# Expert rows added to the output by accumulating scatters in expert order, in place of two half buffers that are loaded and added at the end

## The edit

A job's scatter adds its rows directly to `out` in memory. For that, `x_all` of the first 13 tiles is stored to `out` in four parts as soon as its tiles are finished, and job 0's scatter waits for these stores. A token has one row from each of two experts, so scatters of different experts can meet in a row and those of one expert cannot. GpSimd therefore waits for the landing of scatter j-3 always, and for that of j-1 or j-2 where that one belongs to an earlier expert. VectorE works out which these are, and packs two bits for each job into integer words; GpSimd reads the words, and shifts and masks them to the number that each wait asks for. Three small transfers give the landing counters a start above zero (`PRIMED`). Rows that a job does not own are added to one of the last three tiles of `out`, which the dense results then overwrite: the store of each of those tiles waits for the last scatter on its counter. `halves`, its loads and the adds are gone, as are the column of `slots` and the VectorE step that told lower from higher. Dense products 8 to 11 move in between the jobs.

```diff
-ROW = D + 2
+ROW = D + 1
+PUTS = 3
+PRIMED = 16
...
-        DENSE_AFTER_JOB = {10: 4, 16: 5, 22: 6, 28: 7}
+        DENSE_AFTER_JOB = {9: 4, 12: 5, 15: 6, 18: 7, 21: 8, 24: 9, 27: 10, 30: 11}
...
-        SUM_PARTS = [slice(0, 4), slice(4, 8), slice(8, 11), slice(11, NS)]
+        STORE_PARTS = [slice(0, 4), slice(4, 8), slice(8, 12), slice(12, NS)]
+
+        def landed(j):
+
+            return f"put{j % PUTS}", PRIMED + 16 * (j // PUTS + 1)
...
-                at_least(act, f"put{j % RING}", 16 * (j // RING))
+                if j >= RING:
+                    at_least(act, *landed(j - RING))
                 act.activation(jout[j % RING][:], JOB_BANK[j % 2][:, 0:O], ACT.Relu, scale=0.5).then_inc(m["jrelu_done"], 1)
...
+            def of_earlier_expert(j, back):
+
+                q = (j + PACK - FIRST_PACK) // PACK
+                last = FIRST_PACK - 1 + PACK * q
+                return (words[q] >> (2 * (last - j) + back - 1)) & 16
+
+            def prime(r):
+
+                pool.dma_start(primer.ap()[r:r + 1, :], token[0:1, :]).then_inc(m[f"put{r}"], 16)
+
             def job(j):
+                if j == 0:
+                    pool.wait_ge(m["sum_stored"], 16 * len(STORE_PARTS))
                 pool.wait_ge(m["jidx_done"], j + 1)
                 pool.wait_ge(m["jrelu_done"], j + 1)
-                pool.indirect_dma_start(halves.ap(), bass.IndirectOffsetOnAxis(jidx[j % RING][:, 0:1], 0), jout[j % RING][:], None,
-                                        bounds_check=2 * NS * P - 1, oob_is_err=False).then_inc(m[f"put{j % RING}"], 16)
+                if j >= PUTS:
+                    at_least(pool, *landed(j - PUTS))
+                for back in range(min(PUTS - 1, j), 0, -1):
+                    at_least(pool, f"put{(j - back) % PUTS}",
+                             of_earlier_expert(j, back) + PRIMED + 16 * ((j - back) // PUTS))
+                    pool.sem_inc(m["waits_passed"], 1)
+                pool.indirect_dma_start(out.rearrange("t p d -> (t p) d"), bass.IndirectOffsetOnAxis(jidx[j % RING][:, 0:1], 0),
+                                        jout[j % RING][:], None, bounds_check=TILES * P - 1, oob_is_err=True, compute_op=ALU.add
+                                        ).then_inc(m[f"put{j % PUTS}"], 16)
...
             def prepare(j):
...
-                dve.tensor_scalar(is_high[j % RING][:], wanted[j % RING][:, D + 1:ROW], job_region[:, j:j + 1], float(NS * P),
-                                  ALU.is_lt, ALU.mult).then_inc(m["is_high_done"], 1)
+                if j >= RING:
+                    at_least(dve, *landed(j - RING))
+                trash = token[:, NS + j % PUTS:NS + j % PUTS + 1]
+                dve.scalar_tensor_tensor(out=jidx[j % RING][:], in0=wanted[j % RING][:, D:D + 1], scalar=job_drop[:, j:j + 1],
+                                         in1=trash, op0=ALU.max, op1=ALU.min).then_inc(m["jidx_done"], 1)
...
-            def add_halves(n):
-                ts = SUM_PARTS[n]
-                for h in range(2):
-                    dve.wait_ge(m[f"ld_half{2 * n + h}"], 16)
-                    at_least(dve, "half_added", 2 * n + h)
-                    dve.tensor_tensor(x_all[:, ts, :], x_all[:, ts, :], half[h][:, ts, :], ALU.add).then_inc(m["half_added"], 1)
...
                 sp.wait_ge(S("ld_bias"), 32)
+                for ts in STORE_PARTS:
+                    sp.wait_ge(m["x2_done"], ts.stop)
+                    sp.dma_start(out[ts].rearrange("t p d -> p t d"), x_all[:, ts, :]).then_inc(m["sum_stored"], 16)
...
+                for r in range(PUTS):
+                    sp.wait_ge(m["acc_step"], sum_steps(r + 1, 0))
+                    at_least(sp, *landed(max(range(r, NJ, PUTS))))
+                    sp.dma_start(out[NS + r], acc[r][:]).then_inc(m["dense_stored"], 16)
+                sp.wait_ge(m["dense_stored"], 16 * PUTS)
+                sp.wait_ge(m["sum_stored"], 16 * len(STORE_PARTS))
```

More of the change, by code:

```diff
@@ L55 @@
 CAP = NS * P
-ROW = D + 2
+ROW = D + 1
 NJ = TPB * NS + NE - 1
 NOWHERE = 8192.0
+PUTS = 3
+PRIMED = 16
+PACK = 12
+WORDS = -(-NJ // PACK)
+FIRST_PACK = NJ - PACK * (WORDS - 1)
 RANKS = D + 2 * NE
@@ L71, in kernel_program @@
         slots = nc.dram_tensor("slots", (NE * CAP, ROW), F32)
-        halves = nc.dram_tensor("halves", (2 * NS * P, D), F32)
+        primer = nc.dram_tensor("primer", (PUTS, TILES), F32)
         psum = ctx.enter_context(nc.psum_tensor("psum", [P, 8 * 512], F32))
@@ L103, in kernel_program @@
         pad_row = sb("pad_row", [P, ROW])
+        pack_step = sb("pack_step", [P, NJ])
         flag = sb("flag", [1, 1], I32)
@@ L197, in kernel_program @@
         general_mem.close()
-        late_mem = ExitStack()
-        half = [late_mem.enter_context(nc.sbuf_tensor(f"half{i}", [P, NS, D], F32)) for i in range(2)]
-        late_mem.close()
         q_sb = [sb(f"q_sb{i}", [P, HG, P]) for i in range(2)]
@@ L228, in kernel_program @@
         jidx = [sb(f"jidx{i}", [P, 1], I32) for i in range(RING)]
-        is_high = [sb(f"is_high{i}", [P, 1]) for i in range(RING)]
         counts, blocks, blocks_to = sb("counts", [P, NE]), sb("blocks", [P, NE]), sb("blocks_to", [P, NE])
@@ L234, in kernel_program @@
         job_expert, job_skip, job_last = sb("job_expert", [P, NJ]), sb("job_skip", [P, NJ]), sb("job_last", [P, NJ])
-        job_region, job_seen, job_drop = sb("job_region", [P, NJ]), sb("job_seen", [P, NJ]), sb("job_drop", [P, NJ])
+        job_seen, job_drop = sb("job_seen", [P, NJ]), sb("job_drop", [P, NJ])
+        after_one, after_two, packed = sb("after_one", [P, NJ]), sb("after_two", [P, NJ]), sb("packed", [P, NJ])
+        after_words = sb("after_words", [P, WORDS], I32)
         job_row, job_cols = sb("job_row", [P, NJ], I32), sb("job_cols", [P, NJ], I32)
@@ L261, in kernel_program @@
                  "chosen", "rank_done", "place_step", "placed", "token_set", "sent0", "sent1", "table_step", "table_done",
-                 *(f"ld_job{i}" for i in range(RING)), *(f"put{i}" for i in range(RING)), "jT_done", "jx_hi_done", "jx_lo_done", "jidx_done", "is_high_done",
-                 "je_done", "jrelu_done", "half_added", "sum_stored",
-                 *(f"ld_half{i}" for i in range(8))]
+                 *(f"ld_job{i}" for i in range(RING)), *(f"put{i}" for i in range(PUTS)), "jT_done", "jx_hi_done", "jx_lo_done", "jidx_done", "words_done",
+                 "je_done", "jrelu_done", "sum_stored"]
         m = {n: sem(n) for n in names}
@@ L536, in constants @@
             pool.memset(pad_row[:, D:ROW], NOWHERE).then_inc(S("pad_set"), 1)
+            pool.memset(pack_step[:], float(1 << 2)).then_inc(S("pack_set"), 1)
+            pool.wait_ge(S("pack_set"), 1)
+            pool.memset(pack_step[:, FIRST_PACK::PACK], 0.0).then_inc(S("pack_set"), 1)
             pool.memset(ones16[:], 1.0).then_inc(S("ones16_set"), 1)
@@ L1172, in _ @@
                     job(j)
-                for f in range(2 * GPT, DENSE):
-                    dense(f)
             with pe.Else():
@@ L1358, in slot, with load_words @@
                     return
+                if piece_of(i - GROUPS + SLOTS - 1, PUTS):
+                    prime(i - GROUPS + SLOTS - 1)
+                if i == GROUPS:
+                    load_words()
                 for j in jobs_of(i - 1):
                     job(j)
+            words = {}
+            def load_words():
+                pool.wait_ge(m["words_done"], 1)
+                for q in range(WORDS):
+                    words[q] = pool.value_load(after_words[0:1, q:q + 1], min_val=0, max_val=16 * ((1 << 2 * PACK) - 1))
+            def of_earlier_expert(j, back):
[4 more added lines that the diff above has]
+                pool.dma_start(primer.ap()[r:r + 1, :], token[0:1, :]).then_inc(m[f"put{r}"], 16)
             def job(j):
+                if j == 0:
+                    pool.wait_ge(m["sum_stored"], 16 * len(STORE_PARTS))
                 pool.wait_ge(m["jidx_done"], j + 1)
                 pool.wait_ge(m["jrelu_done"], j + 1)
-                pool.indirect_dma_start(halves.ap(), bass.IndirectOffsetOnAxis(jidx[j % RING][:, 0:1], 0), jout[j % RING][:], None,
-                                        bounds_check=2 * NS * P - 1, oob_is_err=False).then_inc(m[f"put{j % RING}"], 16)
+                if j >= PUTS:
[7 more added lines that the diff above has]
+                                        ).then_inc(m[f"put{j % PUTS}"], 16)
             pool.wait_ge(S("flag_done"), 1)
@@ L1451, in rows_of_jobs @@
                 dve.tensor_reduce(job_last[:], weighed[:], AX.X, ALU.add).then_inc(step, 1)
-                dve.tensor_scalar(job_region[:], job_expert[:], float(CAP), None, ALU.mult)
                 dve.tensor_scalar(job_cols[:], job_expert[:], float(O), None, ALU.mult)
@@ L1460, in rows_of_jobs @@
                 dve.tensor_scalar(job_drop[:], job_seen[:], token[:, 0:1], NOWHERE, ALU.is_gt, ALU.mult).then_inc(step, 1)
+                for back, after in ((1, after_one), (2, after_two)):
```

(20 more changed lines are left out.)

## What the kernel has to compute

```python
x = x + attention(layernorm(x), ctx_2048, itok)
h = layernorm(x)
gate_logits = einsum('nsd,de->nse', h, gate_w) + gate_b
_, top_idx = top_k(gate_logits, 2)
all_out = relu(einsum('nsd,edo->nseo', h, expert_w) + expert_b)
sel = take_along_axis(all_out, top_idx[..., None], axis=2)
out = x + sel.mean(axis=2)
```

## Baseline

| | |
|---|---|
| median of 3 runs | 406.23 us (406.02 to 407.41) |
| profiled execution, its time | 403.54 us |
| profiled execution, its span | 401.8 us |
| granted clock of TensorE, mean | 0.984 |
| busy: PE, DVE, ACT, POOL | 360.0, 282.7, 261.5, 229.8 us |
| chain that ended last, by engine | PE 69%, DVE 10%, issue 8%, ACT 5%, DMA 3%, POOL 2% |

### Profiler output for the unedited kernel

The page is one execution under the profiler, slowest core; times in us unless marked ns, Lnnn a source line. Parts: engine busy times, 40 slices in busy tenths (PEclk is TensorE's granted clock), DMA queues, the critical chain, the costliest instruction groups (busy, mean ns, idle before and its releaser), DMA issues.

```text
span 401.8 us, 10378 instructions
## 1 busy us (share of the span) xinstructions
PE 360.0 (90%) x2507; PEld 291.0 (72%) x2507; DVE 282.7 (70%) x1397; ACT 261.5 (65%) x907; POOL 229.8 (57%) x318
## 2 busy tenths in 40 slices
PE   1989999999999999999999999999997998898820
PEld 1866787776777888787887877878785787777710
DVE  3367887888997888768777777777788474444254
ACT  1347777789777878778777777878786453444410
POOL 4626555457577666676667676676763164546500
PEclk9999999999999999999999999999999999999985
DMA  8963120000000000000000000000000434542096
GB/s 290 365 203 144 45 67 0 2 1 28 2 28 28 2 26 0 26 23 4 26 0 26 13 13 26 0 26 6 23 29 27 108 105 141 168 138 93 20 314 226
DMA packets 18934, 28.27 MB, mean 70 GB/s; under 512 B 2892, under 2 KB 16095, under 8 KB 18256
## 3 DMA queue, kind: packets, MB, share of 16 engines
q1 hardware_dynamic: 15248, 20.25, 15.7%
q0 software_dynamic: 2960, 6.94, 5.0%
q10 hardware_dynamic: 688, 0.64, 0.6%
HBM read 17.81 MB, written 10.91 MB: 71 GB/s over the span
## 4 chain that ended last, share of the span: by engine, by line
PE 69%; DVE 10%; issue 8%; ACT 5%; DMA 3%; POOL 2%; ACTq 0%; DVEq 0%; POOLq 0%
PE psum L1090 14%; PE psum L647 9%; PE psum L649 8%; PE psum L648 7%; PE psum L1159 7%; PE psum L1053 7%; PE psum L1080 5%; DVE nsc L1563 2%; PE psum L1136 2%; DMA wcat<-in_w_kvc 2%; PE psum L362 2%; DVE x_all L1502 1%; PE psum L981 1%; DMA half<-halves 1%; ACT prob L1184 1%
## 5 line engine op out<-in xcount | busy, mean ns | idle before, releaser
L1184 ACT ACTIVATE prob<-nsc,nmax 128x128 f32<-128x128 f32 x256 | 100.8, 396 | 45.3 <-DVE nmax L1563 44.9
L1299 POOL TENSOR_TENSOR q_sb<-rope_a,rope_b 128x256 f32<-128x256 f32 x64 | 47.5, 742 | 68.7 <-DVE rope_b L1532 64.6
L1563 DVE CUSTOM_DVE_ANT_0 nsc<-psum,mask 128x128 f32<-128x128 f32 x256 | 58.6, 285 | 22.3 <-PE psum L1090 22.2
L1090 PE MATMUL psum<-kT_all,qT 128*128 (+1 forms) x512 | 69.4, 279 | 3.4 <-ACT qT L1221 3.3
L1313 POOL TENSOR_TENSOR prob<-prob,prec 128x512 f32<-128x512 f32 x64 | 66.7, 1043 | 7.1 <-DVE prec L1540 7.1
L1090 PEld LDWEIGHTS psum<-kT_all,qT 128*128 128x128 f32 x512 | 62.1, 191 | 7.4 <-ACT qT L1221 3.7
L1365 POOL DMA_INDIRECT halves<-jout,jidx x33 | 33.0, 1001 | 32.0 <-DVE jidx L1474 12.3
L1184 ACT ACTIVATION_READ_ACCUMULATOR prob<-nsc,nmax 128x1 f32 x256 | 48.5, 189 | 0.0
L1053 PE MATMUL psum<-ident,q_sb 128*128 128x128 f32 x256 | 41.9, 286 | 1.7 <-POOL q_sb L1299 1.5
L1053 PEld LDWEIGHTS psum<-ident,q_sb 128*128 128x128 f32 x256 | 26.8, 141 | 20.7 <-issue 11.2
L1159 PE MATMUL psum<-pT,v_cur 128*64 128x256 f32 x256 | 41.8, 405 | 0.0
(11 more groups left out here) (198 smaller groups left out, 870.4 us busy)
## 6 DMA issues: line engine op xcount, KB each, us to landing
wanted<-slots SPq DMA_DIRECT2D x33, 129.0 KB
wo_raw<-in_w_o SPq DMA_DIRECT2D x2, 1024.0 KB, 14.4
we_raw<-in_expert_w SPq DMA_DIRECT2D x1, 2048.0 KB, 7.7
half<-halves SPq DMA_DIRECT2D x4, 512.0 KB, 6.6
x_all<-in_x SPq DMA_DIRECT2D x2, 640.0 KB, 15.8
slots<-pad_row SPq DMA_DIRECT2D x8, 129.0 KB, 3.2
we_raw<-in_ctx_near SPq DMA_DIRECT2D x1, 1024.0 KB, 10.4
out<-x_all SPq DMA_DIRECT2D x2, 512.0 KB, 5.6
```

The lines of the kernel that those rows point to most:

```text
L1090: mm = pe.matmul(B_S[r][:, h, :], qT[r][:, h, :], batch_keys, start=True, stop=True)
L1184: e = act.activation(prob[r][:, h, :], nsc[r][:, h, :], ACT.Exp, bias=nmax[r][:, h:h + 1], scale=-1.0, accum_out=psum_h[r][:, h:h + 1])
L1299: pool.tensor_tensor(q_sb[1 - r][:, :, KVC:P], rope_a[1 - r][:], rope_b[1 - r][:], ALU.add).then_inc(m["rope_joined"], 1)
L1563: e = dve.tensor_tensor_reduce(nsc[r][:, h, :], B_S[r][:, h, :], mask[(k // GPT) % 2][:], -SCALE, BIG, ALU.add, ALU.min, nmax[r][:, h:h + 1])
```

## On the chip

The kernel now needs 2.9% more time.

The kernel became slower: 418.44 us median (415.24 to 419.29) against 406.12 us (405.1 to 407.84) for the kernel before beside it, a ratio of 1.0287 with a 95% interval of 1.0261 to 1.0313. The prediction was 397.5 us. The profiled execution took 418.42 us with a span of 416.5 us, 14.7 us longer than the profiled one before, which was itself 2.6 us faster than its median; the medians differ by 12.3 us.

A forecast was written before the change was run, and what follows sets the result against it. TensorE was to set the pace: last scatter at about 385.9 us, then landing (3 us) and store (3.5 us), ending at about 392.4 us, 9.4 us earlier; with 1 us allowed for scatter lag, 397.5 us was predicted, range 391 to 407.

The forecast's parts named there:

- The tail of loads, adds and stores goes: After the last scatter: 22.4 us before; only a landing, estimated 3 us, and one store, about 3.5 us, remain.
- The four dense products move the last scatter by 4 x 1.63 us: On TensorE, between expert jobs: 1.63 us each, moving the last scatter's start from 379.4 to about 385.9 us.
- A scatter takes 1.7 us within an expert: On GpSimd: the best pace of 1.27 us between scatter starts may rise to 1.7 through shifts and added waits.
- the sum: GpSimd's scatter stream: 26 x 1.7 + 7 x 3.3 = 67 us from 321.7 us, reaching 389 us.
- A scatter at a change costs 3.3 us: On GpSimd, at each of seven changes of expert: waiting for the landing before makes that scatter cost about 3.3 us.
- the estimated landing of 3 us: Behind the last scatter: landing estimated at 3 us with the addition in memory, against 2.06 us before.
- Eight buffers absorb part of the lag: Between GpSimd's 389 us and TensorE's 386 us: buffers absorb part of the lag, 1 us allowed for what shows.
- The strongest way to a slower time: Scatters become the bound: landing 5.5 us, 26 x 2.0 + 7 x 6 = 94 us, time about 427 us; slower 0.15.
- The limit of three scatters in flight: On GpSimd's scatters: in the slower case, this limit and the seven waits together make the scatters the bound.

## Afterwards

### Why the prediction was wrong

The main cause: the order of the scatters is kept by waits for landings, and an adding scatter lands 3.8 us after its start (the median; 4.2 on average for the seven that were waited for). With 0.86 us of issue behind the landing, each of the seven changes of expert takes 5.04 us on average from one scatter to the next, where 1.85 us is GpSimd's pace. The stream of scatters became the bound of the last 90 us, 84.0 us long where it was 57.7. With the experts' rows put into memory of their own, a pair of runs that differ only in these waits took 419.9 us with them and 399.1 us without, and their streams 84.4 and 63.3 us. So some 21 of the 26.3 us by which the stream grew go with the waits; the rest goes with GpSimd's longer hold of each scatter, as far as the run without them shows: 26 of its 32 gaps were GpSimd's own pace of 1.85 us. No run tested that share alone.

Point by point:

- *The tail of loads, adds and stores goes, and about 6.5 us are left behind the last scatter.* Right: 22.4 us became 7.3. The landing was 3.8 us where 3 was estimated.
- *The four dense products move the last scatter by 4 x 1.63 us, so TensorE sets its time.* This did not come to pass: with the dense products put back alone the time was 418.8 us. TensorE was waiting for the scatters. The size was off too: with the waits left out, the rows of all jobs were made in 58.7 us, against 57.3 in the kernel before, with four dense products more among them, so those cost about 1.4 us and not 6.5 (the two kernels differ in other steps too).
- *A scatter takes 1.7 us within an expert, 1.27 and something for shifts.* It was 1.85 in most cases and 1.95 on average, 48.7 us for 25 gaps and 4.5 us more than the sum had for 26 scatters. The reason was not the shifts, which hide behind the busy time (the idle time between two scatters stayed 0.30 us), but the addition: with the scatters writing plainly and all waits and shifts kept, GpSimd was busy 0.97 us again, and most starts within an expert were 1.27 us apart.
- *A scatter at a change costs 3.3 us, and 26 x 1.7 + 7 x 3.3 = 67 us is close to TensorE's pace.* This is the step that failed: the wait at a change was mis-sized. The seven took 35.3 us and not 23.1, which is 12.2 of the 16.7 us that the stream was longer than the sum; the scatters within an expert made the other 4.5. The 3.3 us leave room for the estimated landing of 3 us and 0.30 of issue. They are the figure that plain scatters show: with the addition alone left out, five changes took 3.28 to 3.38 us. For adding scatters the landing is 3.8 us, up to 5.1, and 0.86 us of issue follow it, in which the chain of waits shows GpSimd's sequencer at the lines of the waits and of the next scatter. At the other gaps only 0.30 us stand between two scatters.
- *Eight buffers absorb part of the lag, 1 us shows.* A buffer absorbs a burst. It cannot absorb a stream that is slower on average: 84.0 us of scatters stood against 58.7 us in which the rows are made where the waits are left out. VectorE spent 32.8 us waiting for a landing eight jobs back, and TensorE 11.0 us for VectorE.
- *Not in the sum: the first scatter started 3.5 us later.* Of this, 1.4 us were there long before the change acts (the walk at 240 us), and about 1.75 us came between 306 and 315 us, the stretch in which VectorE takes seven new steps to work out the order, ahead of its work for the last groups of attention. That these steps are the reason was not tested.

The strongest way to a slower time that the prediction gave named the right mechanism, the waits for a late landing, with a landing of 5.5 us and a time of 427 us; a slower time got a chance of 0.15. The limit of three scatters in flight, named beside the waits, held nothing up: 24 of the 25 gaps within an expert are 1.84 to 2.22 us. What would have been needed is a measured landing of an adding scatter, which no row of before had; an estimate that runs 1 us above a plain one was treated as if it were a measurement, and with it the last scatter came out at 386 us by TensorE's pace and at 389 us by GpSimd's; it started at 409.2 us. Where two bounds lie that close and one rests on an unmeasured duration, the range should reach to what that duration could do.

The Trainium skill, DMA: Bandwidth & Descriptors, section "Anatomy of one DMA", puts a transfer that GpSimd issues at about 2.0 us plus its bytes at 436 GB/s, mostly the receipt of the write. By that, 128 KB would land after about 2.3 us (an estimate from that page). Most plain scatters agree (2.06 us for the last one before, 2.42 us in the run that only left the addition out, though one there took 4.12 us); the adding ones do not, at 3.8 us, and the measurement decides. Its section "Two DMAs through the same engine are not ordered" says that only the completion semaphore orders two transfers. That is why the waits cannot simply be dropped where rows can meet; no run here tried it.

### What to carry to other kernels

An accumulating scatter that saves a later load and add buys a dependence in memory: wherever two of them can touch the same row, the second stands behind the whole landing of the first, 3.8 us here and 5.0 from start to start, and not behind an engine's 1.5. Count those places, multiply by a measured landing, and compare the sum with the pace of the engine that feeds the stream, before counting the tail that goes: here 15.1 us of tail were bought with 26.3 us of scatters.

### What the runs showed of the hardware

The addition makes a scatter of the same bytes three times as many packets. The DMA queue of GpSimd from 325 us on (packets, MB, share of 16 engines), first with adding scatters into memory of their own and without the waits, then with plain scatters into the output:

```profile
q0 software_dynamic: 4752, 4.33, 44.1%
```

```profile
q0 software_dynamic: 1584, 4.33, 13.9%
```

For 33 scatters that is 144 packets each against 48, for the same 4.33 MB, and with them GpSimd's busy time goes from 0.97 to 1.54 us. How the longer landing divides between packets, generation and receipt was not measured.

TensorE's granted clock was 1.00 until 365 us in the changed kernel, and 0.83 and 0.80 on average in the two stretches after it (365 to 385 and 385 to 410 us), so part of them ran at the lower of its two levels (1.2 and 2.4 GHz). In the 20 us up to 365 us TensorE had been busy 14.62 us. What this cost was not tested; the last rows were made 9.9 us before their scatter started, so it is not likely to have cost anything.
